# The front of a four-layer graph network: row statistics on GpSimd, two normalised tiles a graph on VectorE, ten turned graphs held, thirty product pairs moved behind the last projection

**Profiler page.** The page is one execution under the profiler, slowest core; times in us unless marked ns, Lnnn a source line. Parts: engine busy times, 40 slices in busy tenths (PEclk is TensorE's granted clock), DMA queues, the critical chain, the costliest instruction groups (busy, mean ns, idle before and its releaser), DMA issues. The chain is left out here.

```text
span 935.9 us, 15625 instructions; the slowest of 8 cores (926.7 to 935.9 us)
## 1 busy us (share of the span) xinstructions
PE 859.3 (92%) x6000; PEld 524.5 (56%) x6000; DVE 779.5 (83%) x1216; ACT 661.3 (71%) x774; POOL 297.2 (32%) x176
## 2 busy tenths in 40 slices
PE   2789999882999999999999999999949999999998
PEld 2689998761434444444444444444525665766787
DVE  3888958998999999999999999999488765868842
ACT  2688976994878888989888899888255152544640
POOL 2334310002524444433433444344120213423420
PEclk9798999755999999999999999999969999999999
DMA  8398725461787778888887888767050002203001
GB/s 239 75 294 255 242 92 164 160 183 64 247 255 229 250 221 273 274 257 244 234 273 248 279 248 257 229 231 238 10 124 1 23 2 68 91 23 114 1 24 68
DMA packets 59033, 159.29 MB, mean 170 GB/s; under 512 B 5584, under 2 KB 28624, under 8 KB 55376
## 3 DMA queue, kind: packets, MB, share of 16 engines
q1 hardware_dynamic: 56368, 154.11, 50.7%
q0 software_dynamic: 2592, 4.20, 3.7%
HBM read 145.51 MB, written 16.97 MB: 174 GB/s over the span
## 5 line engine op out<-in xcount | busy, mean ns | idle before, releaser
L1413 PE MATMUL c_p_u<-c_masked,wh 128*128 128x512 f32 x904 | 398.5, 598 | 5.9 <-DVE c_masked L1658 5.9
L1413 PEld LDWEIGHTS c_p_u<-c_masked,wh 128*128 128x128 f32 x904 | 171.4, 191 | 212.3 <-issue 195.7
L1362 POOL TENSOR_TENSOR c_acc<-c_acc,c_prob 128x1024 f32<-128x1024 f32 x48 | 137.4, 2862 | 189.6 <-ACT c_prob L1508 138.7
L1508 ACT ACTIVATE c_prob<-c_y,exp_bias,bend_sign 128x1024 f32<-128x1024 f32 x128 | 156.1, 1231 | 19.4 <-DVE c_masked L1658 10.8
L1645 DVE SCALAR_TENSOR_TENSOR c_y<-c_p_e,line_scale,c_y 128x1024 f32<-128x1024 f32 x127 | 157.0, 1266 | 11.0 <-ACT c_y L1490 10.4
L1658 DVE TENSOR_TENSOR c_masked<-c_prob,adjr 128x1024 f32<-128x1024 f32 x128 | 157.0, 1246 | 0.0
L1490 ACT ACTIVATE c_y<-eb,relu_bias,relu_scale 128x1024 f32<-128x1024 f32 x125 | 152.4, 1232 | 1.6
L1362 POOL TENSOR_TENSOR c_acc<-c_prob 128x1024 f32<-128x1024 f32 x16 | 42.0, 2625 | 57.8 <-ACT c_prob L1508 57.8
L1362 DVE TENSOR_TENSOR c_acc<-c_acc,c_prob 128x1024 f32<-128x1024 f32 x48 | 58.5, 1218 | 1.0 <-ACT c_prob L1508 0.9
L2020 POOL TENSOR_TENSOR adjr<-adjr,d_kept 128x1024 f32<-128x1024 f32 x16 | 39.4, 2477 | 57.2 <-DMA adjr<-in_adj 57.2
L1545 ACT ACTIVATE c_us<-c_p_u 128x1024 f32<-128x1024 f32 x26 | 26.6, 1024 | 24.2 <-PE c_p_u L1413 24.2
(11 more groups left out here) (477 smaller groups left out, 1751.1 us busy)
## 6 DMA issues: line engine op xcount, KB each, us to landing
adjr<-in_adj_t SPq DMA_DIRECT2D x128, 512.0 KB, 6.9
wh<-wh_dram SPq DMA_DIRECT2D x14, 1024.0 KB, 10.0
wh_dram<-d_adjt SPq DMA_DIRECT2D x10, 1024.0 KB, 6.8
d_zx<-in_x SPq DMA_DIRECT2D x8, 1024.0 KB, 8.4
eb<-e_dram SPq DMA_DIRECT2D x16, 512.0 KB, 5.3
adjr<-in_adj SPq DMA_DIRECT2D x16, 512.0 KB, 3.5
c_rinv_all<-z_dram SPq DMA_DIRECT2D x15, 512.0 KB, 5.4
b_tb<-tau_dram SPq DMA_DIRECT2D x9, 512.0 KB, 4.9
```

The costliest lines, as they stand in the source:

```text
L1362: e.tensor_tensor(acc[:, b % 2, :], first, prob[:, g % PR, :], ALU.add).then_inc(acc_done, 1)
L1413: mm = e.matmul(p_u[:, o, half(h)], w, p, start=(t == 0 and n < 2), stop=(t == T - 1 and n >= len(terms) - 2), skip_group_check=True)
L1508: e.activation(prob[:, g % PR, :], y[:, g % YR, :], ACT.Exp, bias=shift[:, t, b:b + 1], scale=sg[:, t:t + 1]).then_inc(exp_done, 1)
```

**Timings so far.**

- time, median of 2 runs: 936.8 us (934.9 to 938.7)
- time of the profiled execution: 937.72 us
- its span, slowest core (core 0): 935.9 us, cores 926.7 to 935.9 us
- busy in the span: PE 859.3, DVE 779.5, ACT 661.3, POOL 297.2 us
- last `ef` matmuls of graph 15 start: 133.7 us
- first comparison of the counting starts: 154.2 us
- last count on TensorE starts: 210.00 us
- first operation of the attention stage on VectorE (L755) starts: 224.28 us

**Computes.**

```python
h = jnp.maximum(_layernorm(x, axis=-1), 0.0)
Wh = jnp.einsum('bnf,of->bno', h, W)
ei = Wh @ a1
ej = Wh @ a2
att = ei[:, :, None] + ej[:, None, :]
att = _bn(att, g1, b1)                  # statistics over the batch and the columns, one pair for each row i
att = jnp.where(att >= 0, att, ALPHA * att)
att = _bn(att, g2, b2)
att = jax.nn.softmax(att, axis=2)
att = att * adj
h_prime = jnp.einsum('bij,bjo->bio', att, Wh)
...
```

**Modification.** The rewrite does the following.

- `stats_end` (nine small operations now) and `shifts` go from VectorE to GpSimd. The statistics get two buffers.
- ScalarE normalises tiles 0 to 3, VectorE tiles 4 and 5, GpSimd tiles 6 and 7.
- Ten turned graphs are held, not eight.
- Ahead of `ef(15)` TensorE has 34 of the 64 pairs, before it had 43. Between `ef(15)` and the first count it has 13 pairs (15 before), among the counts 11 (6 before), and behind the last count 6 (none before). The last graphs' order is 10, 11, 14, 15, 12, 13, in part.
- Four of the 48 sign tiles become comparisons (84 and 44, from 80 and 48). The rings of compared and sign tiles are 5 and 4 deep, from 3 and 3.
- The first load of `x` is in two halves. Loads of `x` stand ahead of some stores of `Wh`.

```diff
-ON_POOL = 2
+ON_POOL, ON_DVE = 2, 2
...
-    ON_ACT = T - ON_POOL
+    ON_ACT = T - ON_POOL - ON_DVE
...
+    spare = [sb(f"a_parts{k}", [P, 4, N], F16)[:].rearrange("p (c k) n -> p c k n", c=2) for k in range(2)]
...
+    HELD = len(homes)
...
+    pairs = [(b, g) for b in (*range(B - 4), B - 2, B - 1, B - 4, B - 3) for g in range(G)]
+    last = pairs[-2 * G:]
+    pairs[-2 * G:] = sorted(last, key=lambda pair: pair[1] not in LOW)
+    place = {pair: n for n, pair in enumerate(pairs)}
...
+    def dve_values(e, b):
+        late_values(e, b, range(ON_ACT, T - ON_POOL), hd_ready)
...
-        e.scalar_tensor_tensor(shift[:, b % 2, :], sums[:], -0.5, rstd[:, b % 2, :],
-                               ALU.mult, ALU.mult).then_inc(ln_shift, 1)
+        e.tensor_tensor(shift[:, b % 2, :], sums[:], rstd[:, b % 2, :], ALU.mult).then_inc(ln_shift, 1)
...
     def stats_end(e, b):
+
+        parts = [st[:, b % 2, :, k] for k in range(6)]
+        found = lambda n: e.wait_ge(ln_small, b * 7 + n)
+        e.wait_ge(ln_stats, b * T + T)
         after(e, ln_shift, b)
-        row_stats_end(e, b, T, D, st, small, sums, ve, (ln_stats, ln_small, ln_var))
+        e.tensor_tensor(small[:, 0, :], parts[1], parts[4], ALU.subtract).then_inc(ln_small, 1)
+        e.tensor_tensor(small[:, 1, :], parts[2], parts[5], ALU.add).then_inc(ln_small, 1)
+        e.tensor_tensor(sums[:], parts[1], parts[4], ALU.add).then_inc(ln_small, 1)
...
+        e.tensor_tensor(ve[:], small[:, 3, :], small[:, 4, :], ALU.add).then_inc(ln_var, 1)
...
     def parts_free(e):
-        e.wait_ge(wh_done, B * G)
+        e.wait_ge(wh_done, (B - 6) * G)
 
     def banks_taken(e):
         e.wait_ge(low_done, B)
+        e.wait_ge(plain_done, len(plains))
...
-    TAUS, RING, MOM = 6, 3, 8
-    SIGNED = range(1, T, 3)
+    TAUS, ABOVE_RING, SIGNS_RING, MOM = 6, 5, 4, 8
+    is_signed = lambda b, t: t % 3 == 1 and not (t == T - 1 and b % 4 == 3)
...
-            tables["count"](e, 0, {3: (14, 2)})
-            tables["count"](e, 1, {0: (14, 3), 5: (15, 0)})
-            tables["count"](e, 2, {3: (15, 1)})
-            tables["count"](e, 3, {0: (15, 2), 5: (15, 3)})
-            tables["count"](e, 4, {})
...
+            tables["count"](e, 0, {3: (11, 3)})
+            tables["count"](e, 1, {3: (14, 0)})
+            tables["count"](e, 2, {3: (14, 1)})
+            tables["count"](e, 3, {})
+            tables["count"](e, 4, {3: (14, 2)})
+            tables["count"](e, 5, {3: (14, 3)})
+            tables["count"](e, 6, {3: (15, 0)})
+            tables["count"](e, 7, {3: (15, 1)})
+            tables["count"](e, 8, {3: (15, 2)})
             tables["count"](e, 9, {})
...
+            tables["count"](e, 10, {3: (15, 3)})
+            tables["count"](e, 11, {3: (12, 1)})
+            tables["count"](e, 12, {3: (13, 1)})
             tables["count"](e, 13, {})
             tables["count"](e, 14, {})
             tables["count"](e, 15, {})
+            wh_pair(e, 12, 0)
+            wh_pair(e, 12, 2)
+            wh_pair(e, 12, 3)
+            wh_pair(e, 13, 0)
+            wh_pair(e, 13, 2)
+            wh_pair(e, 13, 3)
             tables["spread_tops"](e)
```

More of the change, by code:

```diff
@@ L103, in nodes_programs @@
     rows16 = in_half(flat(ahead["adjr"]))
[L104 to L108, removed]
+    eb16 = [in_half(eb[:])[:, 0] for eb in ahead["eb"]]
+    wh16, own16 = [in_half(flat(wh)) for wh in ahead["wh"]], in_half(flat(early["own"][1]))
+    homes = [(part[:, 0], part[:, 1]) for part in (wh16[0], wh16[1], spare[0], spare[1], rest16[:, 0:2], rest16[:, 2:4])]
+    homes += [(eb16[0], eb16[1])] + [(part[:, 0], part[:, 1]) for part in (rows16[:, 0:2], rows16[:, 2:4], own16)]
+    hth, htl = [home[0] for home in homes], [home[1] for home in homes]
+    HELD = len(homes)
     both = early["adjt"][0][:].rearrange("p t n -> p (t n)").bitcast(F32).rearrange("p (q t d) -> p q t d", q=2, t=T)
@@ L114, in nodes_programs @@
     pw = [bank.rearrange("p (t d) -> p t d", t=2) for bank in (banks["products"][:, 0], banks["products"][:, 1], banks["last"])]
-    bank_of = lambda b, g: pw[(b * G + g) % BANKS]
+    pairs = [(b, g) for b in (*range(B - 4), B - 2, B - 1, B - 4, B - 3) for g in range(G)]
+    last = pairs[-2 * G:]
+    pairs[-2 * G:] = sorted(last, key=lambda pair: pair[1] not in LOW)
+    place = {pair: n for n, pair in enumerate(pairs)}
+    plains, lows = ([pair for pair in pairs if pair[1] in gs] for gs in (PLAIN, LOW))
+    bank_of = lambda b, g: pw[place[b, g] % BANKS]
     def tiles_of(buf, b, g, split):
@@ L160, in load_x @@
             after(e, hp_ready, (b - XS + 1) * ON_POOL)
-        e.dma_start(xin[b % XS], x[graph(b)].rearrange("(t p) d -> p t d", p=P)).then_inc(x_loaded[b % XS], 16)
+            after(e, hd_ready, (b - XS + 1) * ON_DVE)
+        rows_of = x[graph(b)].rearrange("(t p) d -> p t d", p=P)
+        if b == 0:
+            e.dma_start(xin[0][:, 0:T // 2, :], rows_of[:, 0:T // 2, :]).then_inc(x_first, 16)
+            e.dma_start(xin[0][:, T // 2:T, :], rows_of[:, T // 2:T, :]).then_inc(x_loaded[0], 16)
+            return
+        e.dma_start(xin[b % XS], rows_of).then_inc(x_loaded[b % XS], 16)
     def load_weights(e):
@@ L182, in constants, with values_done, late_values, pool_values @@
         e.wait_ge(consts, 5)
+    def values_done(e, b):
+        after(e, h_ready, (b + 1) * ON_ACT)
+        after(e, hp_ready, (b + 1) * ON_POOL)
+        after(e, hd_ready, (b + 1) * ON_DVE)
     def rstds(e, b):
         e.wait_ge(ln_var, b + 1)
[L186 to L187 removed]
+        values_done(e, b - 2)
         e.tensor_tensor(rstd[:, b % 2, :], ve[:], keep["minus_half"][:, 0:T], ALU.pow).then_inc(ln_rstd, 1)
[L190 removed]
+    def late_values(e, b, tiles, done):
         e.wait_ge(ln_shift, b + 1)
         after(e, h_turned, b * 2)
[L194 removed]
+        for t in tiles:
             e.tensor_scalar(h[:, t, :], xin[b % XS][:, t, :], rstd[:, b % 2, t:t + 1], shift[:, b % 2, t:t + 1],
[L196 removed]
+                            ALU.mult, ALU.add).then_inc(done, 1)
+    def pool_values(e, b):
+        late_values(e, b, range(T - ON_POOL, T), hp_ready)
+    def dve_values(e, b):
+        late_values(e, b, range(ON_ACT, T - ON_POOL), hd_ready)
     def shifts(e, b):
         e.wait_ge(ln_rstd, b + 1)
[L200 to L203 removed]
+        e.tensor_tensor(shift[:, b % 2, :], sums[:], rstd[:, b % 2, :], ALU.mult).then_inc(ln_shift, 1)
     def turned_low(e, b, k):
@@ L236, in columns, with h_values @@
             e.tensor_tensor(col[:].rearrange("p t b -> p b t"), ef_ps[:, :, :, c], ef_low[:, :, :, c], ALU.add).then_inc(keep["ef_ready"], 1)
[L238 to L244, removed]
+    def h_values(e, b):
+        e.wait_ge(ln_shift, b + 1)
+        after(e, h_turned, b * 2 - 1)
+        for t in range(ON_ACT):
             e.activation(h[:, t, :], xin[b % XS][:, t, :], ACT.Relu, bias=shift[:, b % 2, t:t + 1],
@@ L256, in take @@
     def take(e, b, g):
-        e.wait_ge(wh_done, b * G + g + 1)
+        e.wait_ge(wh_done, place[b, g] + 1)
         if g == 0 and 2 <= b < B - 6:
             e.wait_ge(wh_stored[b % 2], (b // 2) * 16)
-        if g == 0 and B - 6 <= b < B - 2:
-            e.wait_ge(h_ready, (b + 3) * ON_ACT)
-            after(e, hp_ready, (b + 3) * ON_POOL)
+        if B - 6 <= b < B - 2:
+            values_done(e, b + 2)
         if g in PLAIN:
@@ L285, in turn @@
     def turn(e, b, k):
-        e.wait_ge(h_ready, b * ON_ACT + (T // 2 if k == 0 else ON_ACT))
+        e.wait_ge(h_ready, (b + 1) * ON_ACT)
         if k == 1:
-            after(e, hp_ready, (b + 1) * ON_POOL)
+            e.wait_ge(hp_ready, (b + 1) * ON_POOL)
+            e.wait_ge(hd_ready, (b + 1) * ON_DVE)
         after(e, htl_ready, (b - 1) * 2 + k + 1)
@@ L311, in wh_pair @@
         e.wait_ge(htl_ready, (b + 1) * 2)
-        if b * G + g >= BANKS:
-            after_pair(e, *divmod(b * G + g - BANKS, G))
+        if place[b, g] >= BANKS:
+            after_pair(e, *pairs[place[b, g] - BANKS])
         for t in (g, g + G):
@@ L329, in tables_programs @@
     B, N, T = S.B, S.N, S.T
-    TAUS, RING, MOM = 6, 3, 8
-    SIGNED = range(1, T, 3)
-    COMPARED = tuple(t for t in range(T) if t not in SIGNED)
-    LOW_AFTER = {(0, 6): 14, (3, 2): 15}
+    TAUS, ABOVE_RING, SIGNS_RING, MOM = 6, 5, 4, 8
+    is_signed = lambda b, t: t % 3 == 1 and not (t == T - 1 and b % 4 == 3)
+    all_tiles = [(b, t) for b in range(B) for t in range(T)]
+    sign_at = {tile: n for n, tile in enumerate(tile for tile in all_tiles if is_signed(*tile))}
+    compare_at = {tile: n for n, tile in enumerate(tile for tile in all_tiles if not is_signed(*tile))}
+    done_with = lambda tiles, b: sum(1 for tile in tiles if tile[0] <= b)
+    LOW_AFTER = {(0, 2): 11, (3, 5): 14, (8, 5): 15, (12, 5): 12, (13, 5): 13}
     STORED_AT = {}
@@ L483, in sign @@
         e.wait_ge(tau_loaded[b % TAUS], (b // TAUS + 1) * 16)
[L484 to L487, removed]
+        for t in (t for t in range(T) if is_signed(b, t)):
+            n = sign_at[b, t]
```

(159 more changed lines are left out.)

334 lines of the change are left out of this document (132 added, 202 removed).

**After the run.** About level: a run takes 0.4% less time than it did.

| | before | changed |
|---|---|---|
| time, median | 936.93 us | 932.53 us |
| ratio to before | | 0.996, 95% interval 0.9945 to 0.9975 |
| median span of one core | 930.7 us (29 executions, 232 core spans) | 925.5 us (41 executions, 328 core spans) |
| slowest core above the median core of its execution, mean | 3.3 us | 5.9 us |
| core spans over 4 us above the median span | 10 of 232 (4.3%) | 37 of 328 (11.3%) |

The kernel is 0.4% faster, about 3.7 us. Medians of all executions hold a few disturbed ones, which the ratios and the rows on spans leave out. The span of a core is the time from its first to its last instruction. A single core gains 5.2 us, and the slowest core, which is the metric, keeps less than that.

A forecast was written before the change was run, and what follows sets the result against it. The prediction took TensorE to bound the front once filled; -11.8 - 1.5 + 2.7 + 1 + 1 gave about -8.6 us, so 928 us, range 920 to 939.

The forecast's parts named there:

- the start: Front's start: GpSimd's statistics end the wait for the second graph's shift sooner, put at 1 to 2 us, summed as -1.5.
- the counting: In the counting VectorE is never idle: four more comparisons cost 2.7 us, three more low parts about 1 us.
- nine product pairs fewer ahead of the last projection: Front: at 1.3 us a pair of twelve matmuls, the serial chain to the attention stage starts 11.8 us earlier.
- That the other engines can feed it: Front: ScalarE should be able to feed the earlier start, as two tiles a graph and the moved pairs' takes leave it.
- TensorE bounds the front once it is filled: Front, 100 to 120 us: TensorE was busy for all 20.00 us at full clock, ScalarE 19.93, VectorE 17.12.
- its strongest opposite: Counting: TensorE stays at half clock, eleven pairs make 66 us against 55.3, last six overrun by 6; about 942 us.
- The six pairs behind the last count: Behind the last count, where TensorE was idle for 9.84 us: six pairs take some 10 us and cost 0 to 2.
- keeps its work and its length: The attention stage behind the front and counting was claimed unchanged in work and length, with no term in the sum.

**Why the prediction was wrong.**

The forecast was 928 us, 8.6 us faster. The measured gain is 0.4%, about 3.7 us. The direction was right, the size was not. Of the 4.9 us that are missing, 2.5 us went before the attention stage, in the terms for the start and the counting and in a step left out, and 2.4 us in the stage itself, which the forecast put at nothing.

**The main cause of the gain: TensorE has nine product pairs fewer ahead of the last projection** (34 of 64 in place of 43, so 30 stand behind it where 21 did). The forecast put 9 x 1.3 = 11.8 us on them. TensorE's busy time up to the last projection fell by 11.4 us, and the projection came 11.6 us sooner. With the nine pairs put back alone the kernel took 941.0 us, 0.5% more than before the change, where the changed kernel on the same chip had a ratio of 0.9941; the last projection came 11.5 us later than in that one. This step was right. That the other engines can feed it was right only in part, as the next step shows, and it hangs on GpSimd: with the end of the row statistics and the shifts put back on VectorE alone the kernel took 943.8 us and VectorE was busy for 19.6 of 20 us.

**The start: a term that gave nothing.** The forecast put 1.5 us on the second graph's shift coming sooner. It did come sooner (on core 0 ScalarE began that graph at 24.16 us, before at 28.02), but the last projection moved by 11.6 us in all, no more than the pairs account for. What failed is that TensorE bounds the front once it is filled. Its idle time from 20 to 30 us fell by 3.9 us on the mean of the cores, but from 30 us to the last projection it rose from 1.9 to 6.3 us (on core 0, 2.55 us of 40 to 60 and 2.64 us of 80 to 100), 1.8 us of it in waits for ScalarE's normalised tiles, before 0.6 us. So the head start was gone.

**Ahead of the counting: a step left out.** The serial chain to the thresholds began 11.6 us sooner, the first comparison only 10.6 us. VectorE waits 2.5 us there for the thresholds, which go to memory and come back spread over the partitions, before 0.7 us; 0.8 us of waits for ScalarE fell away. The forecast had no term for this.

**The counting: mis-sized.** The forecast took 3.7 us for four more comparisons and three more low parts. It measured 5.1 us (60.4 for 55.3). The work itself was priced right: VectorE was busy for 3.6 us more. The other 1.5 us is VectorE idle, nearly all of it waiting for TensorE's counts. This idle time rose by 2.3 us where TensorE had half its clock and fell by 0.7 us where it had the full one: in one stretch of 10 us at half clock, with pairs between the counts, TensorE was busy for 10.00 us and VectorE for 8.78. The forecast named this mechanism as its strongest opposite and put 11 us on it; it cost about 1.5 us net, on 25 us at half clock of 60. This is read from the traces and was not tried by a run of its own.

**The six pairs behind the last count: right, and cheaper.** They took 9.4 us, the forecast said some 10, in what was a gap of 9.8 us. They cost nothing, where 1 us was put.

These steps, with 0.6 us that the chain behind the counting got shorter, give -11.6 + 1.0 + 5.1 - 0.6 = -6.1 us at the start of the attention stage, where the forecast had -8.6. The median span of a core over all executions fell by 5.2 us, and by 6.1 us where both kernels ran on one chip.

**The attention stage "keeps its work and its length": the step that failed.** The work was kept, the length was not, on some cores. The metric is the slowest of eight cores, and in the profiled execution three of them took 718.1 to 724.6 us for a stage that takes 712. On the mean of 41 executions the slowest core lies 5.9 us above the median core, before 3.3 us (29 executions, taken with the experiments, where that kernel was 1.1 us faster than beside the changed one). That takes 2.6 us and leaves 2.6 of the 5.2; the 1.1 us make up the rest of the 3.7 measured. With both kernels on one chip the slowest core lay 4.4 us above the median core for 3.3, so 1.1 of 6.1 us was lost, and the ratio was 0.9941. The late cores wait for adjacency tiles and for the spread inverses (6.7 and 4.8 us on the latest one), and their small store of the inverses, for which the load queue stops, takes longer: 96.5 us of stops against 68.8 on an undisturbed core. This much is read from the trace. With three quarters of the reloads of Wh left out no core fell behind (0 of 40 spans, ratio 0.9932, interval 0.9918 to 0.9945). With the stop put behind the next load alone the ratio was 0.9945, the waits for tiles were gone, and a core with long stops still lost 2 us by another wait. Neither is parted from the unchanged kernel run once more, with 3 of 48 late spans and a ratio of 0.9941 (0.9913 to 0.997). So whether traffic between the cores or the stop makes cores late is not shown. That a landing takes long under traffic would fit what the Trainium skill says in "DMA: Bandwidth & Descriptors", section "Latency and other measured facts": the landing of a small transfer is mostly the round trip to the memory, and a lighter load on the memory makes it shorter. No run here shows that shortening clear of the spread: the median landing on a core was 5.0 to 6.1 us with the reloads cut, and 5.0 to 6.3 us in the unchanged kernel run once more. The 2 us that the Trainium skill states there for the memory at high load are exceeded, as the stores land after 3.6 to 10.7 us on core 5; there the measurement decides.

What stays open is why the cores fall behind more often after the change than before it, although the stage's work is the same. With the pairs back, or the statistics back, both of which start the stage some 11 to 13 us later, only one of 13 executions had a core over 6 us above the median, against 18 of 41. But on the chip of those 13 the changed kernel itself had it in one of six only, so the chip may make that difference. No run changed the start of the stage and nothing else.

**What to carry to other kernels.**

Work that TensorE does in program order ahead of the instruction that opens a serial chain costs its full length, even where the other engines seem to be the full ones; count it in that engine's own order, and check that the other engines still feed it: a head start at the front's beginning was lost again in later waits. Look into the gap of a serial chain for a place to put such work, at the clock that is granted there. Where the metric is the slowest of eight cores and the stage behind keeps its loads this busy (a DMA share of 0.75 to 0.9 here), a forecast needs a term for the slowest core's excess over the median one, and a queue that stops for a store's landing is one place to look.

**What the runs showed of the hardware that was not expected.**

- The store of a graph's inverses, 16 rows of 64 values (4 KB), lands after 3.6 to 10.7 us (median 7.1) on the latest core, which moves 225 to 265 GB/s, and after 1.8 to 7.2 us (median 5.0) on an undisturbed core of the same execution, which moves 216 to 261 GB/s. Eight cores' stages of equal code differed by up to 13 us in one execution, at granted clocks of 0.96 to 0.97 on all.
- An operation on 128 x 8 elements takes 0.20 to 0.24 us on GpSimd and starts 0.17 us after the one before it, or some 0.3 us where it needs its result; on VectorE an operation takes 0.17 us and starts 0.09 us, or some 0.2 us, after the one before it. The end of a graph's statistics is eight such operations on GpSimd and takes 1.9 us with its waits (20.29 to 22.17 us on core 0); in the kernel before it was six on VectorE and took 0.9 us there (20.57 to 21.42 us).
- Matmuls that followed each other without a gap from 200.84 us on, behind the counting, ran at half clock first (0.21 us apart at 201.65 us) and at full clock from 204.0 us on (0.11 us apart).
